# Attention by query halves, expert blocks ahead of the context transposes, and narrower relative products in the lead scores

## The chip, the cores and the metric

One core of one Trainium2 chip runs the whole program. The metric is the device time of one execution in microseconds (us). The kernel before took 1180.77 us, the median of three runs (1180.28 to 1183.42).

## The reference, cut to what matters

A transformer layer: attention with relative positions, then a mixture of experts. There are 8 batches of 512 tokens with 128 features, 16 heads of 8 dimensions, 32 experts of 64 inner features and one shared block of 128.

```python
x = L0_attn_hidden_states                          # (8, 512, 128)
h = _layernorm(x) * (1 + ca) + sa
x = x + ga * _L0_attn_ref(h, ...)
h = _layernorm(x) * (1 + cb) + sb
x = x + gb * _L0_ffn_ref(h, ...)

# attention: distances are clipped to +-128
dist = jnp.clip(arange(s)[:, None] - arange(s)[None, :], -128, 128) + 128
scores = einsum('bhqd,bhkd->bhqk', q, k) + einsum('bhqd,qkd->bhqk', q, rel_emb[dist])
attn = softmax(scores / sqrt(8)); local_ctx = attn @ v
global_attn = (elu(q) + 1) @ M / ((elu(q) + 1) @ z)     # linear attention
out = (gate * local_ctx + (1 - gate) * global_attn) @ Wo.T + bo

# experts: 8 of 32 by a grouped top-k, all computed and weighted
routed = einsum('tei,ehi->th', silu(h @ w_gate) * (h @ w_up) * combine, w_down)
shared = silu(h @ sh_gate.T) * (h @ sh_up.T) @ sh_down.T
```

## The kernel before, in words

Each engine has its own hand-written instruction list; semaphores order them. PE is TensorE, DVE VectorE, ACT ScalarE, POOL GpSimd, SP the queue that issues the transfers. For a batch b the work has two stages.

**The attention stage** (`attend`). The scores of 512 keys by 512 queries and 16 heads are cut into 64 tiles: key block `kb` (4 of 128 keys) by query group `g` (16 of 32 queries). Tile n is `kb = n // 16`, `g = n % 16`, so all queries of one key block come first. PE makes a tile in `full_scores`: eight products (line L1134), and for a near tile (key block at most one from the queries' block) sixteen products with the table of relative embeddings (L1141). For a far tile the clipped embedding is one constant per side, already added to the keys (`kst_far`). Of the 64 tiles 40 are near and 24 far. ACT takes the exponential (L610); three PSUM banks take turns. Every 8 tiles are a unit u; while the next unit is scored, PE multiplies the unit's exponentials with the values (`values`, L1157) in four quarters, one for each of the banks 4 to 7, which hold 4 heads each. The last unit's four quarters stand alone at the end. Preparation of batch b+1 (normalisation, projections, splitting keys and queries into bf16 pieces) is spread over this stage at tile numbers (TURN_H, MM_Q, MM_K and so on).

The softmax subtracts a row maximum. It is folded into the products as an extra row of `qst`, so it has to be known before the first tile. It comes from approximate "lead" scores of the batch.

**The stage between** (`after_attend`). The context is copied out of banks 4 to 7 (two by ACT at L638, two by DVE at L989), transposed by PE (`context`, L1242), divided by the softmax sums and combined with the linear attention by DVE (`combine_heads`, L956 to L960, done at `comb_done`), projected, added to x, normalised and routed. Into 18 slots k this stage weaves two other things: the experts of batch b-1 (17 blocks: gate and up products L1200 to L1202, SiLU on ACT L628, product on DVE L857, weighing on POOL L512, down product L1223), and the lead scores of batch b+1. There are 32 lead groups u of 16 queries, two in each of the slots 1 to 16: PE multiplies queries by all 512 keys (content, L1102, two row halves s) and by the relative table over all 512 keys (L1113), and DVE reduces each group of 128 x 1024 to maxima (L842). Two pairs of banks take turns, so group u+2 waits for the maxima of u. Group 0 also waits for `comb_done`, because the context's transposes use the same banks. Batch 0 has no batch before it, so its stage holds no expert blocks.

At the end of slot 17 PE transposes the 32 columns of maxima (L1122), DVE negates them (L847), and SP stores them to DRAM (L398) and, once stored, loads them into the row of `qst` (L404). The attention stage of batch b+1 waits for that (`max_in`).

On every engine a slot does `steps(3k)`, leads, `steps(3k+1)`, the expert block, `steps(3k+2)`; tables such as `PE_AT` say at which step a piece of the attention's tail stands.

Of the kernel before, what the change touches and what calls it, by code (L numbers as in the profile page):

```python
# [64 lines left out]
TAIL_BANK, OUT_BANK = 6, 4  # L65
UNIT = 8
# [9 lines left out]
PART_LINKS = (4, 3, 3, 2, 5, 0)  # L76

# [6 lines left out]
def build(nc, a, out):  # L84
    ctx = ExitStack()
    with ctx:
# [52 lines left out]
        col_max = sb("col_max", [P, 2, NL], BF16)  # L139
        max_rows = sb("max_rows", [2 * NL, P], BF16)  # L140
# [141 lines left out]
        N_MAX = 2  # L282
# [3 lines left out]
        TURN_H, MM_Q, MM_K, MM_V, EXP_NEG, MM_LIN0, MM_LIN1 = 18, 21, 26, 34, 37, 42, 48  # L286
# [4 lines left out]
        DVE_AT = dict(comb=0, hand=2, residual=11, norm=16, route=(25, 28, 31, 34, 37, 40))  # L291
        TURN_C = 52
# [20 lines left out]
        def _(sp):  # L313
# [8 lines left out]
            def load_for_output(b):  # L322
                sp.wait_ge(pv_done, ONE + NU * (b + 1))
                sp.nop(nofuse=True)
                sp.dma_start(x_res, a["x"][bass.ds(b, 1)].rearrange("o (n p) d -> p (o n) d", p=P)).then_inc(res_in, 16)
# [66 lines left out]
            def load_maxima(b):  # L392

                sp.wait_ge(max_in, ONE + 32 * b)
                sp.nop(nofuse=True)
                sp.wait_ge(max_rows_done, b + 1)
                for s in range(2):
                    sp.dma_start(max_dram[s].rearrange("a (u x) -> u a x", x=QL),  # L398
                                 max_rows[NL * s:NL * (s + 1), :].rearrange("u (a x) -> u a x", a=HP)
                                 ).then_inc(max_stored, 16)  # L400
                sp.wait_ge(max_stored, ONE + 32 * (b + 1))
                sp.nop(nofuse=True)
                for s in range(2):
                    sp.dma_start(qst[SLOT * s + MROW:SLOT * s + MROW + 1, s], max_dram[s:s + 1]).then_inc(max_in, 16)  # L404
# [30 lines left out]
            load_maxima(0)  # L435
# [5 lines left out]
            def one_batch(b, fed=None):  # L441
# [8 lines left out]
                load_maxima(b + 1)  # L450
# [114 lines left out]
        def _(act):  # L565
# [36 lines left out]
            def attend(b, prepare_next):  # L602
                for n in range(KB * NG):
                    kb, g, u = n // NG, n % NG, n // UNIT
                    if n % UNIT == 0:

                        act.wait_ge(pv_done, ONE + NU * b + max(u - 1, 0))
# [86 lines left out]
        def _(dve):  # L694
# [135 lines left out]
            def hand_over(b):  # L830

                dve.wait_ge(v_new_done, b + 1)
                dve.wait_ge(pv_done, ONE + NU * b)
# [3 lines left out]
            def lead_maxima(b, u):  # L837
                if u == 0:
                    dve.wait_ge(col_max_turned, ONE + b)
                dve.wait_ge(scores_a, ONE + NL * b + u + 1)  # L840
                pair = 2 * (u % NPAIR)
                dve.tensor_reduce(col_max[:, :, u], ps[:, pair:pair + 2, :], AX_X, ALU.max).then_inc(group_maxima, 1)  # L842

            def negate_maxima(b):
# [549 lines left out]
```

## Time and profile before

| | us |
|---|---|
| median of 3 runs | 1180.77 |
| the profiled execution | 1179.8 |
| its span, first to last instruction | 1178.0 |
| PE busy | 1049.5 (89%) |
| DVE busy | 676.7 (57%) |
| ACT busy | 485.2 (41%) |
| POOL busy | 333.7 (28%) |

The busy shares are over the whole span. The profiled execution lies 0.97 us under the median. One round of the two stages takes about 134 us and repeats six times with expert blocks in it; ahead of them stand the start and batch 0, and behind them the last batch and its own experts. The mean clock granted to TensorE was 0.949 of full speed.

### The profile page before, as it was taken

The numbers are of one execution on the slowest core, as the hardware profiler recorded it, in microseconds if no ns is written. First come the engines' busy times: TensorE is split into PE (matmuls) and PEld (weight loads), VectorE is DVE, ScalarE is ACT, GpSimd is POOL, SyncE is SP. The second block draws the span as 40 slices with busy tenths as digits, with TensorE's granted clock in tenths as the row PEclk, the third lists the DMA queues.
The fourth block names the chain that finished last, engine by engine and source line by source line (L and its number), as shares of the span: only waits on it lengthen the run. The fifth ranks groups of instructions, "written<-read, shape, count | busy, mean of one in ns | idle before, by whom it ended". The sixth has DMA issues, their size and how long they took to land. (4 is left out here: it accounts for less than half of the span.)

```text
span 1178.0 us, 33097 instructions
## 1 busy us (share of the span) xinstructions
PE 1049.5 (89%) x14468; PEld 655.1 (56%) x14468; DVE 676.7 (57%) x1274; ACT 485.2 (41%) x788; POOL 333.7 (28%) x233
## 2 busy tenths in 40 slices
PE   4658976998989999899989999899989989899978
PEld 2216732775557654675457745675447745676545
DVE  5892559346865288454865288553875288503522
ACT  2105620663236531573227622564227522464312
POOL 4410500141323233051323233061323223001524
PEclk8658989899999999899999999999999999899989
DMA  5940431044402352044511443043611444002232
GB/s 116 279 147 17 146 115 30 12 160 123 147 25 81 127 147 82 22 148 114 159 35 44 153 135 105 21 145 99 167 45 34 152 130 121 12 3 83 73 92 71
DMA packets 88447, 115.44 MB, mean 98 GB/s; under 512 B 21824, under 2 KB 66752, under 8 KB 83776
## 3 DMA queue, kind: packets, MB, share of 16 engines
q1 hardware_dynamic: 88304, 113.33, 32.5%
q8 instruction: 114, 1.87, 0.6%
q14 instruction: 29, 0.24, 0.1%
HBM read 78.04 MB, written 35.26 MB: 96 GB/s over the span
## 5 line engine op out<-in xcount | busy, mean ns | idle before, releaser
L610 ACT ACTIVATE probs<-ps 128x512 f32<-128x512 f32 x512 | 294.2, 600 | 168.7 <-PE ps L1141 140.3
L842 DVE TENSOR_REDUCE col_max<-ps 128x2 bf16<-128x1024 f32 x256 | 301.5, 1226 | 66.3 <-PE ps L1113 66.3
L512 POOL TENSOR_TENSOR probs<-probs,spread 128x512 f32<-128x512 f32 x128 | 164.3, 1283 | 473.8 <-DVE probs L857 454.8
L628 ACT ACTIVATE probs<-ps 128x512 f32<-128x512 f32 x136 | 81.5, 600 | 320.8 <-PE ps L1202 319.1
L1141 PE MATMUL ps<-qrel,rel 128*128 128x32 bf16 x5120 | 210.8, 194 | 0.0
L1141 PEld LDWEIGHTS ps<-qrel,rel 128*128 128x128 bf16 x5120 | 181.9, 102 | 0.0
L1157 PE MATMUL ps<-probs,v_ones 128*32 128x256 f32 x2048 | 158.7, 390 | 2.5 <-ACT probs L610 1.5
L1134 PE MATMUL ps<-qst,kst 128*128 128x64 bf16 x2560 | 134.7, 198 | 22.6 <-DMA qst<-max_rows_by_slot 20.2
L1134 PEld LDWEIGHTS ps<-qst,kst 128*128 128x128 bf16 x2560 | 102.0, 101 | 83.2 <-issue 50.8
L1102 PE MATMUL ps<-k_pc,content_op 64*128 64x512 bf16 x512 | 92.7, 409 | 57.0 <-DVE col_max L842 39.1
L1223 PE MATMUL ps<-probs,wd 128*128 128x512 f32 x272 | 138.1, 595 | 0.0
L857 DVE TENSOR_TENSOR probs<-ps,probs 128x512 f32<-128x512 f32 x136 | 93.1, 685 | 40.1 <-PE ps L1202 37.2
L1102 PEld LDWEIGHTS ps<-k_pc,content_op 64*128 64x128 bf16 x512 | 21.0, 94 | 139.0 <-issue 138.7
L989 DVE COPY probs<-ps 128x512 f32<-128x512 f32 x16 | 10.3, 686 | 146.6 <-PE ps L1157 146.6
L1113 PE MATMUL ps<-rel_lead,rel_op 64*64 64x512 bf16 x1024 | 94.3, 422 | 0.0
L1200 PE MATMUL ps<-h_hi,wg_lo 128*128 128x512 f32 x136 | 75.0, 552 | 0.9 <-issue 0.9
L1134 PEld LDWEIGHTS ps<-qst,kst_far 128*128 128x128 bf16 x1536 | 53.9, 98 | 38.2 <-ACT probs L610 25.4
L499 POOL TENSOR_TENSOR rel_op<-lead,ownb 128x1024 bf16<-128x1024 bf16 x32 | 59.9, 1900 | 41.8 <-DMA lead<-q_lead_rows 41.8
L491 POOL TENSOR_TENSOR content_op<-q_pc,ownb 128x1024 bf16<-128x1024 bf16 x32 | 65.8, 2083 | 10.0 <-DVE q_pc L779 10.0
L1134 PE MATMUL ps<-qst,kst_far 128*128 128x64 bf16 x1536 | 66.4, 194 | 0.6
L1200 PE MATMUL ps<-h_hi,wu_lo 128*128 128x512 f32 x136 | 55.1, 405 | 9.9 <-DVE probs L857 9.8
L1223 PEld LDWEIGHTS ps<-probs,wd 128*128 128x128 f32 x272 | 51.1, 190 | 16.1 <-issue 4.8
(154 smaller groups left out, 1078.1 us busy)
## 6 DMA issues: line engine op xcount, KB each, us to landing
spread<-combine_rows SPq DMA_DIRECT2D x256, 128.0 KB, 3.2
qrel<-q_rows SPq DMA_DIRECT2D x32, 384.0 KB
qst<-q_rows SPq DMA_DIRECT2D x16, 384.0 KB
kst<-k_rows SPq DMA_DIRECT2D x16, 384.0 KB
kst_far<-k_rows SPq DMA_DIRECT2D x16, 384.0 KB
q_rows<-q_pc SPq DMA_DIRECT2D x8, 384.0 KB, 2.9
k_rows<-k_pc SPq DMA_DIRECT2D x8, 384.0 KB, 2.9
q_rows<-q_even SPq DMA_DIRECT2D x8, 384.0 KB, 3.2
```

The costliest lines, as they stand in the source:

```text
L512: pool.tensor_tensor(inner[:, n % NINNER, :], gated[:, n % NGATED, :], spread[:, n % NSPREAD, :], ALU.mult).then_inc(inner_done, 1)
L610: act.activation(probs[:, u % 2, :, q0:q0 + QG], bank[n % NT].rearrange("p (h q) -> p h q", q=QG), ACT.Exp, scale=SCORE_SCALE).then_inc(ex ...
L628: act.activation(silu_g[:, n % 2, :], bank[4], ACT.Silu).then_inc(silu_done, 1)
L842: dve.tensor_reduce(col_max[:, :, u], ps[:, pair:pair + 2, :], AX_X, ALU.max).then_inc(group_maxima, 1)
L857: dve.tensor_tensor(gated[:, n % NGATED, :], bank[5], silu_g[:, n % 2, :], ALU.mult).then_inc(gated_done, 1)
L1102: pe.matmul(bank[pair + s], content_op[rows, 2 * u:2 * u + 2].rearrange("p c a i -> p (c a i)"), k_pc[rows, 0, :], start=True, stop=False, ...
L1113: last = pe.matmul(ps[SLOT * c:SLOT * (c + 1), pair + s, :], rel_op[rows, j].rearrange("p a i -> p (a i)"), rel_lead[rows, t0:t0 + S], sta ...
L1134: last = pe.matmul(dst.rearrange("p (s a q) -> p a s q", s=2, a=HP)[:, hp], cut(keys[:, hp, :], kb), qst[:, :, hp, QG * g:QG * (g + 1)], s ...
L1141: last = pe.matmul(by_query[:, :, j:j + 2], rel[:, t0:t0 + P], qrel[:, :, q0:q0 + 2], start=False, stop=(j == QG - 2), skip_group_check=True)
L1157: last = pe.matmul(ps[32 * j:32 * (j + 1), 4 + c, QU * half:QU * (half + 1)], v_ones[:, kb, VP * (4 * c + j):VP * (4 * c + j) + 32], probs ...
L1200: pe.matmul(dst, w_lo, h2_hi[:], start=True, stop=False)
L1223: pe.matmul(bank[7], wd[:, n, :], src, start=(n == 0), stop=(n == BLK)).then_inc(down_mm, 1)
```

## The change

Four things change.

1. `tile_of` puts the tiles of queries 0 to 255 first (all four key blocks), then those of queries 256 to 511. Tile numbers of three pieces of preparation move (MM_LIN0, MM_LIN1, TURN_C).
2. The maxima go in two lots of 16 groups. Lot 0 is transposed after slot 9 and negated in slot 10, lot 1 at the end as before. The attention stage waits for lot 0 at its start and for lot 1 at tile 32. They are stored and loaded by half rows, four transfers a lot.
3. `pv_done` now counts each quarter of the values, so that banks 4 to 7 are copied one after another (4 and 6 by ACT, 5 and 7 by DVE). In slots 0 and 1 PE and DVE put the expert block first: block 0 ahead of the context's transposes, block 1 ahead of the first leads. DVE's `combine_heads` moves from step 0 to step 2.
4. A lead group's relative product covers only the near key blocks, `near_columns`: 256 of 512 columns for the groups 0 to 7 and 24 to 31, and 384 for the groups 8 to 23. The content product is cut at the same place: near columns with `k_pc`, the rest with `far_pc`, the keys with the clipped embedding added.

In the diff the first `after_attend` is ACT's (DVE's does the same with c in (1, 3)), the slot loop behind it DVE's, and the last one PE's.

```diff
+def tile_of(n):
+    half, rest = divmod(n, KB * NG // 2)
+    return rest // UNIT, half * UNIT + rest % UNIT
+def near_columns(u):
+    qb = u * QL // P
+    return P * max(qb - 1, 0), P * min(qb + 2, KB)
-        TURN_H, MM_Q, MM_K, MM_V, EXP_NEG, MM_LIN0, MM_LIN1 = 18, 21, 26, 34, 37, 42, 48
+        TURN_H, MM_Q, MM_K, MM_V, EXP_NEG, MM_LIN0, MM_LIN1 = 18, 21, 26, 34, 37, 50, 54
-        TURN_C = 52
+        TURN_C = 58
-        TURN_AT = len(LEADS)
+        TURN_AT = (9, len(LEADS))
+        LEADS_FIRST = 2
...
                 load_stacks(b + 1, fed)
-                load_maxima(b + 1)
+                load_maxima(b + 1, 0)
+                load_maxima(b + 1, 1)
...
             def after_attend(b, feed, maxima_next):
-                act.wait_ge(pv_done, ONE + NU * (b + 1))
-                for c in range(2):
+                for c in (0, 2):
+                    act.wait_ge(pv_done, ONE + 4 * NU * (b + 1) - 3 + c)
                     act.copy(ctx_t[:, c, :], bank[4 + c]).then_inc(ctx_copied_a, 1)
...
                 for k in range(SLOTS):
                     n = k - FIRST_BLOCK
                     steps(3 * k)
+                    if k < LEADS_FIRST and feed and 0 <= n <= BLK:
+                        gate_block(b - 1, n)
+                    if maxima_next and k == TURN_AT[0] + 1:
+                        negate_maxima(b + 1, 0)
...
             def lead_scores(b, us, far=True):
+                        lo, hi = near_columns(u) if far else (0, S)
-                        pe.matmul(bank[pair + s],
+                        pe.matmul(ps[:, pair + s, lo:hi],
                                   content_op[rows, 2 * u:2 * u + 2].rearrange("p c a i -> p (c a i)"),
-                                  k_pc[rows, 0, :], start=True, stop=False, tile_position=(SLOT * s, 0),
+                                  k_pc[rows, 0, lo:hi], start=True, stop=False, tile_position=(SLOT * s, 0),
+                    for s in range(2 if far else 0):
+                        columns = slice(0, lo) if lo > 0 else slice(hi, S)
+                        pe.matmul(ps[:, pair + s, columns],
+                                  far_pc[rows, 0, columns], start=False, stop=True, tile_position=(SLOT * s, 0),
...
-                                             rel_lead[rows, t0:t0 + S], start=False, stop=True,
+                                             rel_lead[rows, t0 + lo:t0 + hi], start=False, stop=True,
...
             def attend(b, prepare_next, fed=None):
-                pe.wait_ge(max_in, ONE + 16 * N_MAX * (b + 1))
+                pe.wait_ge(max_in, ONE + 32 * (2 * b + 1))
                 for n in range(KB * NG):
+                    if n == KB * NG // 2:
+                        pe.wait_ge(max_in, ONE + 32 * (2 * b + 2))
...
                 for k in range(SLOTS):
                     n = k - FIRST_BLOCK
-                    steps(3 * k)
...
-                    steps(3 * k + 1)
+                    if k >= LEADS_FIRST:
+                        steps(3 * k)
+                        leads_of(k)
+                        steps(3 * k + 1)
                     if feed and 0 <= n <= BLK:
+                        if n == 0:
+                            pe.wait_ge(ctx_copied_a, 2 * b + 1)
+                            pe.nop(nofuse=True)
                         gate_block(b - 1, n)
+                        if n == 0:
+                            pe.wait_ge(ctx_copied_v, 2 * b + 1)
                         up_block(b - 1, n)
+                    if k < LEADS_FIRST:
+                        steps(3 * k)
+                        steps(3 * k + 1)
+                    if k < LEADS_FIRST:
+                        leads_of(k)
...
+                    if maxima_next and k == TURN_AT[0]:
+                        pe.wait_ge(sigmoid_done, b + 1)
+                        turn_col_max(b + 1, 0)
```

PE's list of the kernel before, from the last values of an attention stage on. The transposes of the context are `ident,probs` x16, an expert block the six products with `wg` and `wu`, the leads `content_op` and `rel_op`, and `ident,probs` x4 the transposes of the combined context.

```order
L1157 MATMUL ps<-probs,v_ones 32x256 x20
L1242 MATMUL ps<-ident,probs 128x128 x16
L1200 MATMUL ps<-h_hi,wg_lo 128x512
L1201 MATMUL ps<-h_lo,wg_hi 128x512
L1202 MATMUL ps<-h_hi,wg_hi 128x512
L1200 MATMUL ps<-h_hi,wu_lo 128x512
L1201 MATMUL ps<-h_lo,wu_hi 128x512
L1202 MATMUL ps<-h_hi,wu_hi 128x512
L1102 MATMUL ps<-k_pc,content_op 128x512 x4
L1113 MATMUL ps<-rel_lead,rel_op 64x512 x8
```

The same engine with the change, from the transposes of the context on (block 0 now stands ahead of them).

```order
L1283 MATMUL ps<-ident,probs 128x128 x16
L1241 MATMUL ps<-h_hi,wg_lo 128x512
L1242 MATMUL ps<-h_lo,wg_hi 128x512
L1243 MATMUL ps<-h_hi,wg_hi 128x512
L1241 MATMUL ps<-h_hi,wu_lo 128x512
L1242 MATMUL ps<-h_lo,wu_hi 128x512
L1243 MATMUL ps<-h_hi,wu_hi 128x512
L1133 MATMUL ps<-k_pc,content_op 128x256 x2
L1140 MATMUL ps<-far_pc,content_op 128x256 x2
L1133 MATMUL ps<-k_pc,content_op 128x256 x2
L1140 MATMUL ps<-far_pc,content_op 128x256 x2
L1152 MATMUL ps<-rel_lead,rel_op 64x256 x8
```

The block between the transposes and the leads is now block 1, and the leads' content products are in four pieces instead of two, with half the columns in each product of this slot.

DVE's list with the change from the copies out of the banks on: L876 is the product of an expert block, L975 to L979 the combination, L851 the hand-over of the values, L859 the maxima.

```order
L1008 COPY probs<-ps 128x512 x2
L876 TENSOR_TENSOR probs<-ps,probs 128x512
L975 RECIPROCAL den_inv<-ps 128x64
L976 TENSOR_SCALAR den_inv<-den_inv,gate 128x64
L977 TENSOR_TENSOR probs<-ps,den_inv 128x512
L979 TENSOR_TENSOR probs<-probs,linear_even 128x512
L851 COPY v_ones<-x_pre 128x4x16x8
L876 TENSOR_TENSOR probs<-ps,probs 128x512
L859 TENSOR_REDUCE col_max<-ps 128x2 x4
```

Before, the two L876 stood behind the combination and behind the first two maxima; the combination came directly behind the copies.

## Rows read from the trace of the kernel before

**Rows 1.** Busy time by stage: busy us (instructions) of each engine, PE clock, DMA share, GB/s

```profile
612.10:674.50 62.40, 61.55 (x1436) 45.97 (x1436) 26.76 (x83) 41.83 (x71) 18.68 (x11) 0.97 0.30 96
674.50:746.30 71.80, 65.50 (x372) 33.91 (x373) 56.56 (x74) 18.24 (x27) 21.46 (x17) 1.00 0.37 104
...
880.40:942.40 62.00, 60.97 (x1436) 45.38 (x1436) 26.12 (x83) 41.83 (x71) 18.68 (x11) 1.00 0.30 97
```

**Rows 2.** Waits of the whole span: who waited for whom, us in total, times, longest

```profile
PE ps L1134 <- DMA qst<-max_rows_by_slot: 20.2, 8, 4.6
```

**Rows 3.** Timeline, end of a stage: start, us, engine, line, operation [idle before]

```profile
607.39 0.24 PE L1122 MATMUL ps<-identb,col_max 128*64 128x128 bf16 x1
...
608.33 0.69 DVE L873 TENSOR_TENSOR h_lo<-probs,h_hi 128x512 fp32r<-128x512 f32 x1
...
609.53 0.66 PE L1042 MATMUL ps<-ident,probs 128*128 128x128 f32 x4 [0.84 <-ACT probs L633]
...
612.13 0.41 PE L1134 MATMUL ps<-qst,kst 128*128 128x64 bf16 x8 [1.94 <-DMA qst<-max_rows_by_slot]
```

**Rows 4.** Timeline, the same place behind batch 0, without expert blocks

```profile
204.90 0.69 DVE L873 TENSOR_TENSOR h_lo<-probs,h_hi 128x512 fp32r<-128x512 f32 x1
...
208.53 0.61 PE L1134 MATMUL ps<-qst,kst 128*128 128x64 bf16 x8 [4.32 <-DMA qst<-max_rows_by_slot]
```

**Rows 5.** Timeline, the first attention stage's first products

```profile
93.95 0.61 PE L1134 MATMUL ps<-qst,kst 128*128 128x64 bf16 x8 [4.55 <-DMA qst<-max_rows_by_slot]
```

**Rows 6.** Timeline, from the last values to the second leads

```profile
671.80 2.69 PE L1157 MATMUL ps<-probs,v_ones 128*32 128x256 f32 x40
...
676.06 1.94 PE L1242 MATMUL ps<-ident,probs 128*128 128x128 f32 x16 [1.57 <-DVE probs L989]
...
680.55 0.61 PE L1102 MATMUL ps<-k_pc,content_op 64*128 64x512 bf16 x4 [1.15 <-DVE probs L960]
...
681.63 2.36 DVE L842 TENSOR_REDUCE col_max<-ps 128x2 bf16<-128x1024 f32 x2 [0.28 <-PE ps L1113]
...
683.68 0.84 PE L1102 MATMUL ps<-k_pc,content_op 64*128 64x512 bf16 x4
```

**Rows 7.** Timeline, one late slot

```profile
730.14 0.61 PE L1102 MATMUL ps<-k_pc,content_op 64*128 64x512 bf16 x4
...
730.67 0.63 PE L1113 MATMUL ps<-rel_lead,rel_op 64*64 64x512 bf16 x8
731.14 2.36 DVE L842 TENSOR_REDUCE col_max<-ps 128x2 bf16<-128x1024 f32 x2 [0.59 <-PE ps L1113]
...
731.23 0.50 PE L1200 MATMUL ps<-h_hi,wg_lo 128*128 128x512 f32 x1
...
731.57 0.39 PE L1201 MATMUL ps<-h_lo,wg_hi 128*128 128x512 f32 x1
...
731.80 0.40 PE L1202 MATMUL ps<-h_hi,wg_hi 128*128 128x512 f32 x1
...
733.68 0.60 PE L1102 MATMUL ps<-k_pc,content_op 64*128 64x512 bf16 x4
```

**Rows 8.** Groups by line of the whole span: the leads' weight loads

```profile
L1102 PEld LDWEIGHTS ps<-k_pc,content_op 64*128 64x128 bf16 x512 | 21.0, 94 | 139.0 <-issue 138.7
```

**Rows 9.** Timeline, attention stage at the key projection and the first far tiles

```profile
638.55 1.15 ACT L590 COPY q_lead<-q_pc 128x512 bf16<-128x512 bf16 x1
...
639.09 0.64 PE L1134 MATMUL ps<-qst,kst_far 128*128 128x64 bf16 x16
...
639.59 2.56 ACT L610 ACTIVATE probs<-ps 128x512 f32<-128x512 f32 x5
639.66 0.64 PE L1157 MATMUL ps<-probs,v_ones 128*32 128x256 f32 x8
640.26 0.89 PE L1134 MATMUL ps<-qst,kst_far 128*128 128x64 bf16 x16
641.08 0.64 PE L1157 MATMUL ps<-probs,v_ones 128*32 128x256 f32 x8
```

More of the change, by code:

```diff
@@ L65 @@
 TAIL_BANK, OUT_BANK = 6, 4
+MAX_BANK = (TAIL_BANK, 3)
 UNIT = 8
@@ L434, in _ @@
             load_stacks(0)
-            load_maxima(0)
+            load_maxima(0, 0)
+            load_maxima(0, 1)
             def first_spreads(f):
@@ L986, in after_attend @@
                 batch_columns(mod_post, 2, 5, b)
-                dve.wait_ge(pv_done, ONE + NU * (b + 1))
-                for c in range(2, 4):
+                for c in (1, 3):
+                    dve.wait_ge(pv_done, ONE + 4 * NU * (b + 1) - 3 + c)
                     dve.tensor_copy(ctx_t[:, c, :], bank[4 + c]).then_inc(ctx_copied_v, 1)
@@ L995, in after_attend @@
                             lead_maxima(b + 1, u)
-                    if maxima_next and k == TURN_AT:
-                        negate_maxima(b + 1)
+                    if maxima_next and k == TURN_AT[1]:
+                        negate_maxima(b + 1, 1)
                     steps(3 * k + 1)
-                    if feed and 0 <= n <= BLK:
+                    if k >= LEADS_FIRST and feed and 0 <= n <= BLK:
                         gate_block(b - 1, n)
@@ L1074, in linear_half, with lead_scores @@
                 last.then_inc(linear_mm, 1)
-            def lead_scores(b, us):
+            def lead_scores(b, us, far=True):
                 for u in us:
+                    if far and u == (0 if b > 0 else LINEAR_AT + 1):
+                        pe.wait_ge(far_pieces_done, ONE + b + 1)
+                        pe.nop(nofuse=True)
                     if u % (NL // N_OPS) == 0:
@@ L1107, in lead_scores @@
                     pair = 2 * (u % NPAIR)
+                    lo, hi = near_columns(u) if far else (0, S)
                     for c in range(2):
@@ L1112, in lead_scores, with turn_col_max @@
                             rows = slice(SLOT * s, SLOT * (s + 1))
-                            last = pe.matmul(ps[SLOT * c:SLOT * (c + 1), pair + s, :],
+                            last = pe.matmul(ps[SLOT * c:SLOT * (c + 1), pair + s, lo:hi],
                                              rel_op[rows, j].rearrange("p a i -> p (a i)"),
-                                             rel_lead[rows, t0:t0 + S], start=False, stop=True,
+                                             rel_lead[rows, t0 + lo:t0 + hi], start=False, stop=True,
                                              tile_position=(SLOT * s, SLOT * c), skip_group_check=True)
                     last.then_inc(scores_a, 1)
-            def turn_col_max(b):
-                pe.wait_ge(group_maxima, NL * (b + 1))
+            def turn_col_max(b, half):
+                pe.wait_ge(group_maxima, NL * b + NL // 2 * (half + 1))
                 pe.nop(nofuse=True)
-                pe.transpose(bank[0].bitcast(BF16)[0:2 * NL, 0:P], col_max[:].rearrange("p s u -> p (s u)"),
-                             identb[:]).then_inc(col_max_turned, 1)
+                pe.transpose(bank[MAX_BANK[half]].bitcast(BF16)[0:NL, 0:P],
+                             col_max[:, half].rearrange("p s u -> p (s u)"), identb[:]).then_inc(col_max_turned, 1)
             def full_scores(b, n):
-                kb, g = n // NG, n % NG
+                kb, g = tile_of(n)
                 dst = bank[n % NT]
@@ L1145, in values @@
             def values(b, u, quarters, fed):
-                kb, half = u // 2, u % 2
+                half, kb = u // KB, u % KB
                 if u == 0 and 0 in quarters:
@@ L1310, in _ @@
             for u in range(NL):
-                lead_scores(0, [u])
+                lead_scores(0, [u], far=(u > LINEAR_AT))
                 if u == LINEAR_AT:
```

80 lines of the change are left out of this document (47 added, 33 removed).

## The prediction

> **What bounds the kernel now.** I read the table of busy time by stage first. PE is busy 61.6 of 62.4 us in an attention stage and 65.5 of 71.8 in the stage between, where DVE has 56.6 [rows 1]. So PE bounds nearly everything, and a change is worth what it takes from PE's list or from PE's waits. Next come the waits: the tile scores waited 20.2 us in 8 places for the maxima's transfer [rows 2]. In the start and behind batch 0 no expert block stands between the leads, and DVE with 1.18 us a group (2.36 for two, rows 7) sets the pace there. The timelines then show the three places where the change acts: the end of a stage [rows 3 to 5], its beginning [rows 6], a slot in its middle [rows 7], and the far tiles [rows 9].
>
> **Part 1, maxima in two lots.** Between the transposes of maxima (607.39) and the first tile (612.13) lie negation, store and load. PE filled that with the end of the experts, until its output transposes ended at 610.19, and then waited 1.94 us [rows 3]. Behind batch 0 and in the start nothing fills it: 4.32 and 4.55 us [rows 4, 5]. The other six make 20.2 - 8.9 = 11.3. With the change lot 0 is transposed seven slots earlier, and a slot is 3.54 us (730.14 to 733.68, rows 7), so it is there 25 us ahead. SP reaches its store once the expert rows up to block 15 are asked for, around slot 12, still five slots ahead. What is late next is DVE's split of h2: it ends at 609.02, before PE is free, so the six gaps go whole. Behind batch 0 it ends at 205.59, while PE is free at 204.21, so 1.4 us stay and 2.9 go [rows 4]. Sum: 11.3 + 2.9 + 4.55 = 18.8 us, between 14 (if a new wait of 0.6 us stands in each place) and 20.2. Lot 1 lands about when the one lot did, plus nothing; tile 32 starts some 30 us into the stage, so its wait is hidden.
>
> It costs one more transpose on PE in slot 9, 0.24 us [rows 3], on PE's path in six stages: 1.4. DVE's second negation hides in its wait of 0.59 us in a full slot [rows 7], but not where DVE sets the pace (start and batch 0): 0.2 each. Together 1.8 lost.
>
> **Part 2, the order around the context.** PE waited 1.57 us for the copies and 1.15 for the combination [rows 6]; it looks as if 2.7 us a stage were to be had. I follow the chain. Values end at 674.49; (671.80 + 2.69), and now only the last bank's copy of 0.7 us follows. But PE first does block 0, which in this trace is 1.5 us (six products at 0.23 apart and a first at 0.34, rows 7), so the transposes start when they did, at about 676.0. `comb_done` comes from them through DVE, unchanged, just ahead of the leads at 680.55. The first leads start there as before. What moved is block 1: it lies ahead of them, so PE reaches the second leads 1.5 us earlier. These wait, though: their second half needs the maxima of group 1, which DVE ends at 683.99 (681.63 + 2.36). Already before, this product took 0.84 us instead of 0.61 because it waited for that [rows 6]. DVE's own work ahead of its first maxima is again one block product, the combination and the hand-over. So PE's gain becomes a wait for DVE in slot 2, and the second leads end when they did. I take 0 for the six stages. Behind batch 0 there is no block to put first: the transposes start 0.6 us earlier. In the last stage there are no leads, so the gain should survive: 1.2 us of the 1.57 and the gap at the combination. Sum 1.8; ends 0 and 16 (2.7 x 6).
>
> **Part 3, narrower relative products.** In a full slot two groups take 0.53 us for the content products (two sets of two side by side) and 0.56 for the relative ones (two sets of four) [rows 7]. 512 columns alone take 0.23 us (731.57 to 731.80), so a set is its columns plus 0.03 to 0.05. For 256 columns a relative set falls by 0.115, two sets by 0.23. The content sets become four with the same columns in all; each new one adds the fixed 0.03, so 0.06. That is 0.17 a slot for the eight outer slots (groups 0 to 7 and 24 to 31). For the middle eight 384 columns save 2 x 0.058 = 0.115; against it stand 0.06 and the short far set: its 128 columns last 0.058 us, but the next weights take 0.094 to load [rows 8], which shows 0.04 uncovered, twice. I take 0.02. A stage: 8 x 0.17 + 8 x 0.02 = 1.5; six stages 9.1 us. DVE keeps up, as it waited 0.59 us in each such slot [rows 7]. Where DVE sets the pace (start, batch 0) nothing is won. Neither the far product nor a 256-column set stands in this trace. Ends: +15 (only the columns count: 0.115 x 2 x 8 + 0.058 x 2 x 8 = 2.8, less a bit for early slots that wait), and a loss when a far set costs what a full one does, worked out as rival D.
>
> The Trainium skill ("TensorE: Matmul & The Clock Gate", section "Part 3: Packing small matmuls — row/col tiling") says that a weight load overlaps running products only if it goes to other rows of the array. This is rival C. Measured here it does not hold for 512 columns: were each load bare, a set would be 0.23 + 0.094, and it is 0.27.
>
> **Part 4, queries in halves.** The stage has the same 64 tiles. But sixteen far tiles (24 to 39) now stand in a row, where eight did. With its quarter of values a pair of far tiles is 1.14 us on PE (0.57 for the tiles, 639.09 to 639.66, and as much for the values), and ACT needs 1.02 for two exponentials (2.56 for 5, rows 9); near tiles leave ACT far more room. Into this row fall ACT's key bias and `copy_lead` (tile 26, 1.15 us for the copy alone). Before, they fell on the last two near tiles and PE lost 0.25 us behind them (640.26 to 641.08 is 0.82 where 0.57 is usual). Now ACT starts with no room: with three banks I get 0.55 lost, so 0.3 more in seven stages, 2.1 us. The other way goes the clock: the stage from 612.10 ran at a mean granted 0.97 and took 62.4, that from 880.40 at 1.00 and took 62.0 [rows 1]. The fall to 1.2 GHz followed PE's waits at the stage's start, which now shrink by half. Five stages could give 0.4 each; I take half, 1.0. Together 1.1 lost, between 5 lost (the whole 0.8 of one ACT delay in seven stages) and 2 won.
>
> **The sum.** 18.8 - 1.8 + 1.8 + 9.1 - 1.1 = 26.8 us. Span 1178.0 - 26.8 = 1151.2; the execution lies 1.8 around its span (1179.8), so 1153.0; the median of the runs is 0.97 above this execution, so 1154.0.
>
> **Rivals.**
> A: part 2 does pay. DVE's combination or maxima come earlier than I think, because copies and SiLU overlap better, and PE keeps 1.5 us a stage: 9 us more, 1145. For it: PE idles 2.7 us there [rows 6]. Against: the second leads waited for DVE already.
> B: the maxima's wait goes, and another takes its place. ACT falls behind in the long row of far tiles by its whole key bias and copy (1.7 us) in seven stages, beyond the 0.3 I charge: 1.4 x 7 = 10 more, 1164. For it: ACT needs 1.02 of each 1.14 us, so a delay is caught up only over many tiles. Against: PE's key projection at the same place and three banks give ACT room.
> C: weight loads of the new content sets are bare. 6 stages x 32 groups x 0.094 = 18 us more than the sum has, 1172. For it: nothing here is as short as these sets.
> D, the slower side: a far set costs a full set and the gap at the switch from the content to the relative shape. Price 0.27 + 0.08 = 0.35 us a group over 192 groups = 67 us, less the 0.03 x 192 = 5.8 already in the sum: 1154 + 61 = 1215. It decides from 0.17 us a group on: there the loss eats the 26.8 (0.17 x 192 = 32.6, less 5.8). For it: no product with split columns in one accumulation stands in the trace. Against: tile scores run eight products of 64 columns, each with its own weights, in 0.41 us in all [rows 3], so short products do not cost full ones.
>
> **How the numbers follow.** A measurement of this kernel tells about 0.3%, 3.5 us, from no change. Forecast 0.65, A 0.13, B 0.11, C 0.06, D 0.05. The likeliest case alone runs from 1149 to 1159: parts 1 and 3 at 15 to 20 and 6 to 12. The range reaches to A and B, 1144 to 1166; it leaves out C, D and tails. All but D are faster by over 3.5 us; some of D's weight lies at small prices that end near no change: faster 0.94, same 0.02, slower 0.04.
>
> **What would show it.** The tile scores' wait for the maxima falls from 20.2 to near 0, with 1.4 us behind batch 0 for `h2_split`. The stage between loses 1.9 (gap) plus about 1.3 us, from 71.8 to near 68.6. The gap before the context's transposes is gone, but the second leads show a wait of over 1 us for DVE maxima in slot 2. A late slot is 3.37 us in place of 3.54, a middle one 3.52. Attention stages stay at 62 to 63 us with PE held up around tiles 28 to 32. I am wrong if a late slot is longer than before (C, D), if attention stages are over 63.5 (B), or if the second leads end a microsecond earlier after the values (A).

## The result, and the profile after

| | before | after |
|---|---|---|
| median of 4 runs (lowest to highest), us | 1180.69 (1180.28 to 1183.42) | 1150.43 (1147.44 to 1151.62) |
| span of the profiled execution, us | 1178.0 | 1148.8 |
| first tile product of batch 0 | 93.95 | 92.26 |
| first tile of batch 0 to first tile of batch 1 | 114.58 | 115.00 |
| first tile of batch 1 to first tile of batch 7 | 805.68 | 780.69 |
| from there to the end of the span | 163.8 | 160.9 |

The ratio is 0.9735, 95% interval 0.9712 to 0.9759. Of the 29.2 us between the spans the six repeated stage pairs give 25.0, the last stages 2.9 and the start 1.7; the stage behind batch 0 gives nothing (-0.4).

Busy time by stage of the kernel after, batch 4 (the columns of [rows 1]):

```profile
598.70:660.80 62.10, 60.90 (x1439) 45.42 (x1436) 28.55 (x85) 42.73 (x73) 19.37 (x11) 1.00 0.27 87
660.80:728.40 67.60, 63.01 (x439) 36.40 (x437) 55.58 (x73) 17.37 (x26) 21.44 (x17) 1.00 0.41 120
```

The attention stage stays, and the stage between is 67.6 us where it was 71.8 [rows 1]. PE's waits, of the whole span:

```profile
PE ps L1173 <- ACT probs L627: 6.7, 14, 0.6
...
PE ps L1173 <- DMA qst<-max_rows_by_slot: 5.0, 1, 5.0
```

Of eight waits for the maxima's transfer, 20.2 us [rows 2], one is left: the start's. The end of a stage, timeline of the kernel after, against [rows 3]:

```profile
596.06 0.23 PE L1161 MATMUL ps<-identb,col_max 128*32 128x128 bf16 x1
...
596.64 0.79 SPq L412 DMA_DIRECT2D max_rows_by_slot<-max_rows  x2
596.98 0.69 DVE L892 TENSOR_TENSOR h_lo<-probs,h_hi 128x512 fp32r<-128x512 f32 x1
...
598.19 0.66 PE L1067 MATMUL ps<-ident,probs 128*128 128x128 f32 x4 [0.84 <-ACT probs L650]
...
598.68 0.40 PE L1173 MATMUL ps<-qst,kst 128*128 128x64 bf16 x8
```

Lot 1 is stored at 596.64, and the tiles start at 598.68 without waiting for it, directly behind the output transposes. In [rows 3] they waited 1.94 us.

The start did not go that way. Timeline of the kernel after:

```profile
68.89 0.85 SPq L412 DMA_DIRECT2D max_rows_by_slot<-max_rows  x2
...
89.67 1.30 SPq L418 DMA_DIRECT2D qst<-max_rows_by_slot  x2
...
92.26 0.61 PE L1173 MATMUL ps<-qst,kst 128*128 128x64 bf16 x8 [4.99 <-DMA qst<-max_rows_by_slot]
```

Lot 0's store is issued at 68.89, behind all the stack transfers of batch 0 (L388 to L398), and its load waits for it until 89.67. DVE had the lot ready at 68.60, 19 us before PE was free for the first tile (92.26 - 4.99 = 87.27), and PE waited 4.99 us all the same, where it was 4.55 before [rows 5]. So the 1.7 us that the start gave do not come from this wait: PE was free 2.1 us earlier than before (89.40), and no run shows why.

### The profile page after: what moved, and what is told of

Read it like the earlier page. It is cut to its first block and busy times, and to the rows that moved or that the text cites. A ratio compares the mean times of both kernels' runs of the same rounds, so it can differ in the third digit from the quotient of the medians.

```text
span 1148.8 us, 34185 instructions
## 1 busy us (share of the span) xinstructions
PE 1038.7 (90%) x14962; PEld 670.5 (58%) x14962; DVE 689.2 (60%) x1282; ACT 485.7 (42%) x788; POOL 338.8 (29%) x233
## 5 line engine op out<-in xcount | busy, mean ns | idle before, releaser
L859 DVE TENSOR_REDUCE col_max<-ps 128x2 bf16<-128x1024 f32 x256 | 302.9, 1227 | 60.5 <-PE ps L1152 59.2
L1173 PE MATMUL ps<-qst,kst 128*128 128x64 bf16 x2560 | 130.3, 195 | 10.2 <-DMA qst<-max_rows_by_slot 5.0
L1173 PEld LDWEIGHTS ps<-qst,kst 128*128 128x128 bf16 x2560 | 99.3, 99 | 62.4 <-issue 48.1
L1133 PE MATMUL ps<-k_pc,content_op 64*128 64x384 bf16 (+2 forms) x512 | 82.4, 341 | 53.8 <-DVE col_max L859 36.5
L876 DVE TENSOR_TENSOR probs<-ps,probs 128x512 f32<-128x512 f32 x136 | 93.1, 684 | 49.8 <-PE ps L1243 37.5
L1133 PEld LDWEIGHTS ps<-k_pc,content_op 64*128 64x128 bf16 x512 | 27.7, 95 | 134.2 <-issue 130.1
L1152 PE MATMUL ps<-rel_lead,rel_op 64*64 64x384 bf16 (+2 forms) x1024 | 77.5, 356 | 0.0
L508 POOL TENSOR_TENSOR content_op<-q_pc,ownb 128x1024 bf16<-128x1024 bf16 x32 | 69.3, 2191 | 9.6 <-DVE q_pc L796 9.6
L1140 PE MATMUL ps<-far_pc,content_op 64*128 64x128 bf16 (+1 forms) x486 | 64.3, 264 | 0.0
```

The lines of the kernel that those rows point to most:

```text
L859: dve.tensor_reduce(col_max[:, u // (NL // 2), :, u % (NL // 2)], ps[:, pair:pair + 2, :], AX_X, ALU.max).then_inc(group_maxima, 1)
L876: dve.tensor_tensor(gated[:, n % NGATED, :], bank[5], silu_g[:, n % 2, :], ALU.mult).then_inc(gated_done, 1)
L1133: pe.matmul(ps[:, pair + s, lo:hi], content_op[rows, 2 * u:2 * u + 2].rearrange("p c a i -> p (c a i)"), k_pc[rows, 0, lo:hi], start=True, ...
L1152: last = pe.matmul(ps[SLOT * c:SLOT * (c + 1), pair + s, lo:hi], rel_op[rows, j].rearrange("p a i -> p (a i)"), rel_lead[rows, t0 + lo:t0 ...
L1173: last = pe.matmul(dst.rearrange("p (s a q) -> p a s q", s=2, a=HP)[:, hp], cut(keys[:, hp, :], kb), qst[:, :, hp, QG * g:QG * (g + 1)], s ...
```

## The experiments

**Is it the lots?** The kernel after, with the attention stage waiting for both lots ahead of its first tile:

```diff
-                pe.wait_ge(max_in, ONE + 32 * (2 * b + 1))
+                pe.wait_ge(max_in, ONE + 32 * (2 * b + 2))
```

> All of the change, but the attention stage waits for both lots of maxima at its start. Theory T (the wait was PE's own idle time, and taking it away is worth all of it): the gap of 1.9 us returns in six stages (2.1 each with the overlap of the first tile), behind batch 0 the stage starts about 3 us later, in the start about 4.6 us, because lot 1 is stored and loaded only behind lot 0: 20 us more than the changed kernel, near 1171. Rival R (the gap would be filled by another wait anyway, so that the gain of the changed kernel came from elsewhere): under 5 us more, below 1156.

Measured: 1181.9 us, ratio 0.9993 (0.9972 to 1.0013). The whole gain was gone, though narrow leads and quartered copies were still in. The waits for the transfer are 29.9 us (10.3 in the start, 5.0 behind batch 0, 2.3 in each other stage but one of 3.1), 25 more than after. The other part is the clock: it fell at the start of six attention stages and also in slots 1 and 2 of four stages between (423.2, 556.3, 689.4 and 826.0 us), for 1.5 to 2.5 us each. Busy time of this run in one such fall, PE at work for all of it:

```profile
556.30:559.70 3.40, 3.40 (x18) 2.15 (x18) 2.36 (x2) 0.60 (x1) 0.00 (x0) 0.50 0.53 154
```

So the lots matter most, but this run overprices them: the two transfers in a row land later than the one did (2.3 against 1.9), and neither theory had these falls in slots 1 and 2, so that both missed the total.

**Is the new order worth anything?** The old place of the leads and the old step (0 in place of 2) of DVE's combination, all else as in after:

```diff
-        DVE_AT = dict(comb=2, ...
+        DVE_AT = dict(comb=0, ...
-        LEADS_FIRST = 2
+        LEADS_FIRST = 0
```

> All of the change, but slots 0 and 1 in the old order (context transposes ahead of block 0, leads ahead of block 1, DVE's combination directly behind the copies). Theory T (the second leads wait for DVE's maxima, so the order is worth nearly nothing in the six middle stages): at most 0.4 us a stage and 1.5 in the last, 2 to 4 us more, 1152 to 1154. Rival A of the prediction (PE's idle time was really won): 1.5 us a stage or more, 9 to 12 us more, above 1159.

Measured: 1146.49 us, ratio 0.9716 (0.969 to 0.9742): 4 us less than after by the medians, 2 by the ratios, whose intervals overlap. Both theories had expected more time, not less. The stages tell the two apart: each of the six is 67.17 us in place of 67.61, and the one stage behind batch 1 also lacks the fall of the clock that after has there (69.22 us). The last values are followed by 101.00 us of PE's work in place of 100.32, but the other runs that keep the new order in the last stage have 99.5 to 101.15, so nothing can be told of the order there. The beginning of a stage, first in the timeline of the kernel after:

```profile
660.75 0.50 PE L1241 MATMUL ps<-h_hi,wg_lo 128*128 128x512 f32 x1
...
662.25 1.91 PE L1283 MATMUL ps<-ident,probs 128*128 128x128 f32 x16
...
666.72 0.28 PE L1133 MATMUL ps<-k_pc,content_op 64*128 64x256 bf16 x2 [1.15 <-DVE probs L979]
...
669.06 0.28 PE L1133 MATMUL ps<-k_pc,content_op 64*128 64x256 bf16 x2 [0.80 <-DVE col_max L859]
...
670.19 0.29 PE L1133 MATMUL ps<-k_pc,content_op 64*128 64x256 bf16 x2 [0.74 <-DVE col_max L859]
```

Then in that of this run:

```profile
658.13 1.94 PE L1283 MATMUL ps<-ident,probs 128*128 128x128 f32 x16 [0.97 <-DVE probs L1008]
...
662.62 0.29 PE L1133 MATMUL ps<-k_pc,content_op 64*128 64x256 bf16 x2 [1.14 <-DVE probs L979]
...
666.10 0.28 PE L1133 MATMUL ps<-k_pc,content_op 64*128 64x256 bf16 x2 [0.17 <-DVE col_max L859]
```

The chain is context transposes, DVE's combination, first leads, maxima, second leads. With the new order block 0 (662.25 - 660.75 = 1.50 us) stands ahead of it; with the old one PE waits 0.97 us for the copies, which are quick now that they follow values by quarters. The whole chain starts 0.46 us later, and PE gives that back in slots 1 and 2: its waits are 1.15 + 0.80 + 0.74 = 2.69 us, against 0.97 + 1.14 + 0.17 = 2.28. The quarters alone brought the first leads from 6.06 to 5.46 us behind the values: 0.6 us a stage.

**Both at once.** Old order and the wait for both lots (the two diffs above together):

> The attention stage waits for both lots at its start (as in the first experiment), and slots 0 and 1 are in the old order. Theory O (the new order gathers PE's waits into slots 1 and 2, and with the wait at the stage's start the clock falls there too, 1.5 us a time): without the new order no fall of the clock in the stages between, which take 69.5 to 70 us with the gap in place of 71.6, near 1171. Rival P (the falls come with the wait at the stage's start and not with the order): falls at the same places, 1178 or more.

Measured: 1172.86 us, ratio 0.9934 (0.9912 to 0.9957), under the first run by 9 us (medians) or 7 (ratios). The six stages between are 69.63 to 69.86 us, 10.0 us less in sum than in the first run, with no fall of the clock in slots 1 and 2. The attention stages behind them are 4.0 us longer in sum: the fall at their start lasts 6.8 us in five of six, where it lasted 3.4 us in four of six. The difference in slots 1 and 2 shows a second price of the new order. In the profiled executions of the seven kernels with it (after and six runs), 13 of 42 such stages had a fall to 1.2 GHz in slots 1 and 2, worth 1.5 to 2.7 us; in the six kernels of this document that have the other changes and the old order, none of 36. The cause inside the order is not shown. The waits in slots 1 and 2 are longer with it, but they are as long in the 29 stages without a fall as in the 13 with one, and the kernel before has waits of 1.57 and 1.15 us at the same place [rows 6] and no fall there in any of its six stages.

**The leads' width.** All leads 512 columns wide again, in all stages; then in the stage behind batch 0 alone:

```diff
+                far = False                      # in lead_scores, ahead of the products
```
```diff
-                            lead_scores(b + 1, [u])
+                            lead_scores(b + 1, [u], far=False)
```

> All of the change, but content and relative products of every lead group over all 512 columns as before. Theory T: the six middle stages lose 1.7 to 1.9 us each, 10 to 11 together, and the stage behind batch 0 wins 3 back because PE is busier there and keeps 2.4 GHz: 7 to 8 us more, near 1158. Rival N (the narrower products are worth the 1.5 us a stage of the prediction and have no part in the slower stage behind batch 0): 9 us more, near 1159.5, with that stage unchanged at 51.7 us from the last values to the last maxima.

> All of the change, but the leads of the stage behind batch 0 (no expert blocks in it) over all 512 columns; the six others stay narrow. Theory T (with narrow products PE does too little there, its clock stays at 1.2 GHz for 41 us, and DVE waits for it): the clock is back at 2.4 GHz for most of the stage and the stage is 3 us shorter, 1147.5. Rival N (the stage is longer for another reason, the earlier start or the later hand-over): no difference, 1150.5.

Measured: 1161.85 us, ratio 0.9844 (0.9818 to 0.987), and 1149.76 us, 0.9741 (0.9708 to 0.9774). The first has 69.74 us a stage in place of 67.61, so the narrow leads are worth 2.13 us in each of six. The second differs from after by nothing that can be told. Both were to bring back 3 us behind batch 0, if the narrow products there held the clock low; neither did: the last maxima end 53.0 and 51.3 us behind the last values, where it was 48.2 before and 51.3 after. That theory fell. In the second the clock did come back for 6.8 us, from 181.8 to 188.6, and it made no difference to the end of the stage.

Where 2.13 comes from is seen in two slots. A late slot is one of the eight outer ones, whose groups have 256 near columns (groups 0 to 7 and 24 to 31); it compares with [rows 7]:

```profile
718.28 0.28 PE L1133 MATMUL ps<-k_pc,content_op 64*128 64x256 bf16 x2
...
718.40 0.27 PE L1140 MATMUL ps<-far_pc,content_op 64*128 64x256 bf16 x2
...
718.51 0.27 PE L1133 MATMUL ps<-k_pc,content_op 64*128 64x256 bf16 x2
...
718.62 0.27 PE L1140 MATMUL ps<-far_pc,content_op 64*128 64x256 bf16 x2
...
718.82 0.41 PE L1152 MATMUL ps<-rel_lead,rel_op 64*64 64x256 bf16 x8
...
719.16 0.50 PE L1241 MATMUL ps<-h_hi,wg_lo 128*128 128x512 f32 x1
719.18 2.36 DVE L859 TENSOR_REDUCE col_max<-ps 128x2 bf16<-128x1024 f32 x2 [0.39 <-PE ps L1152]
```

And a middle slot, whose groups (8 to 23) have 384:

```profile
689.94 0.34 PE L1133 MATMUL ps<-k_pc,content_op 64*128 64x384 bf16 x2
...
690.11 0.22 PE L1140 MATMUL ps<-far_pc,content_op 64*128 64x128 bf16 x2
...
690.48 0.52 PE L1152 MATMUL ps<-rel_lead,rel_op 64*64 64x384 bf16 x8
...
690.93 0.19 PEld L1241 LDWEIGHTS ps<-h_hi,wg_lo 128*128 128x128 f32 x1 [0.31 <-issue]
```

In the outer slot the sets start 0.11 us apart, so 256 columns carry hardly any fixed part, and from the first lead to the first expert product it is 0.88 us where it was 1.09 (730.14 to 731.23, rows 7). In the middle slot a 384-column set takes 0.17 us and the 128-column set behind it 0.06 (690.11 to 690.17): nothing of a weight load is exposed, and the block is 0.99 us. A late slot fell from 3.54 to 3.34 us, a middle one from 3.55 to 3.45.

**What holds the clock behind batch 0?** Busy time between 180 and 200 us, where only leads run; the tenth column is the granted clock. Before:

```profile
180.00:200.00 20.00, 13.66 (x116) 5.07 (x114) 19.66 (x18) 2.17 (x3) 0.00 (x0) 1.00 0.06 17
```

After:

```profile
180.00:200.00 20.00, 17.47 (x129) 6.15 (x129) 17.84 (x17) 0.58 (x2) 0.00 (x0) 0.50 0.08 21
```

In after PE stood at 1.2 GHz from 171.3 to 212.3 us, and DVE, which sets the pace there, was busy 17.8 us in place of 19.7. Two extra products a group over 64 rows (into a bank that nothing reads at that time):

```diff
+                            for _ in range(2):
+                                pe.matmul(bank[7], content_op[0:SLOT, 2 * u:2 * u + 2].rearrange("p c a i -> p (c a i)"),
+                                          k_pc[0:SLOT, 0, :], start=True, stop=True, tile_position=(0, 0), ...
```

> The changed kernel, and in the stage behind batch 0 each lead group is followed by two more products of 512 columns into a bank that nobody reads then. Theory C (that stage runs at the pace of DVE plus a wait for a PE at 1.2 GHz; with PE busy the clock stays at 2.4 and the stage falls from 51.3 to about 48.3 us up to the last maxima): 3 us less in spite of the added work, near 1147.5. Rival N (the stage is longer for the added transposes or the order, not for the clock): the clock rises or not, and the stage stays above 51 us.

Measured: 1167.68 us, ratio 0.988 (0.9839 to 0.992). The last maxima came 71.7 us behind the values. In the row PE never paused, and the clock stayed low for 71.7 us from 158.5 on:

```profile
180.00:200.00 20.00, 20.00 (x107) 7.20 (x103) 12.22 (x14) 2.34 (x3) 0.00 (x0) 0.50 0.03 9
```

The Trainium skill ("TensorE: Matmul & The Clock Gate", section "What's actually happening") has the array's clock follow how busy PE has been; by that this stage would have been back at 2.4 GHz. This row disagrees, and the row decides.

What was left to vary was how much of the array a product fills. One extra product a group over all 128 rows, on top of the combined version below:

```diff
+                            pe.matmul(bank[7], identb[:], k_pc[:, 0, :], start=True, stop=True)
```

> The previous kernel with one extra product of 128 rows by 128 columns by 512 columns (bf16, into a bank that nothing reads) for every group of lead products in the stage behind batch 0; its result is used by nothing. Theory F (the granted clock stays at 1.2 GHz there because all running products fill 64 rows; products over all 128 rows bring it to 2.4 GHz): the stage shows the granted clock at 1.00 for nearly its whole length, the extra products cost under 0.25 us a group, and the last maxima start about 48 to 52 us behind the last values, as in the kernel before. Rival N (the rows make no difference): the clock stays at 0.50 for most of the stage as with the extra products over 64 rows, each extra product costs 0.4 us or more, and the stage grows to over 60 us, the median to 1152 us or more.

Measured: 1141.82 us, ratio 0.9665 (0.9633 to 0.9696). Work that nothing uses made the stage 2.7 us shorter (50.53 in place of 53.21 in the version without it, whose clock was low from 167.2 to 208.2):

```profile
180.00:200.00 20.00, 16.59 (x161) 6.79 (x165) 19.68 (x20) 0.50 (x2) 0.00 (x0) 1.00 0.02 5
```

The two are level up to the fourteenth of the 32 maxima, 27.7 us behind the values in both. From there to the last DVE needs 20.9 us at 2.4 GHz and 23.6 at 1.2; the kernel before needed 20.8 and the kernel after 23.7. So the low clock accounts for nearly all of the 3.0 us by which the maxima of the kernel after come later than before.

Two controls: the same single product cut to the upper 64 rows, and two products over all rows.

```diff
-                            pe.matmul(bank[7], identb[:], k_pc[:, 0, :], start=True, stop=True)
+                            pe.matmul(bank[7], identb[0:SLOT], k_pc[0:SLOT, 0, :], start=True, stop=True,
+                                      tile_position=(0, 0), skip_group_check=True)
```
```diff
+                            for _ in range(2):
+                                pe.matmul(bank[7], identb[:], k_pc[:, 0, :], start=True, stop=True)
```

> The run with one extra product of 128 rows a group in the stage behind batch 0, with that product cut to the upper 64 rows (64 rows by 128 columns by 512 columns): the same number, order and columns, only the rows differ. Theory F (products over all 128 rows are what brought the granted clock to 2.4 GHz there): the clock stays at 0.50 for about 40 us as in the kernel after, and the last maxima come 51 us or more behind the last values. Rival G (any additional running product does it, and the two extra products a group of the earlier run failed because they kept PE from ever waiting): the clock stands at 1.00 from about 180 us on, and the last maxima come at 48.6 us.

> The run with one extra product of 128 rows a group in the stage behind batch 0, with two of them a group. Theory F: the granted clock is 1.00 there for at least as much of the stage as with one; a group then has 0.47 us more on PE than without extra products, which DVE's 1.18 us a group still covers, and the last maxima come 48.3 to 49.5 us behind the last values. Rival G (what let the clock rise was that PE still waited now and then): with more work on PE the clock stays at 0.50 as with the two extra products over 64 rows, and the last maxima come at over 60 us.

Measured: 1150.21 us, 0.9742 (0.9712 to 0.9771), with the last maxima 57.3 us behind the values; and 1143.13 us, 0.9674 (0.9654 to 0.9695), with 50.0. The first of them:

```profile
180.00:200.00 20.00, 20.00 (x123) 7.53 (x119) 15.54 (x14) 1.15 (x2) 0.00 (x0) 0.50 0.02 6
```

The second:

```profile
180.00:200.00 20.00, 19.36 (x176) 6.77 (x178) 19.27 (x18) 0.28 (x1) 0.00 (x0) 1.00 0.03 7
```

Same number, same columns, same place: 64 rows left the clock at 1.2 GHz, 128 rows brought 2.4. So in this stage the rows decided it. Two full products came out at 50.0 us, half a microsecond above the expected 49.5 and 1.4 above one product. That is not the clock: its fall at 203.1 comes behind the last maxima (202.4), and up to them it was low for 6.8 us, against 10.2 with one product. PE was busy 19.36 of the 20 us, where it was 16.59 with one. What stays open is why the kernel before ran its own 64-row leads at 2.4 GHz from 180 to 203 us, and what in the change took that away: neither the columns (the two runs on the leads' width) nor the order of the leads (the run with the old slots was low from 169.9 on) is it.

**The start.** Lot 0 negated ahead of the wide copy, its store ahead of the second half of the stack transfers:

```diff
+                    if lot and s == 0:
+                        store_maxima(b, 0)
...
-            load_stacks(0)
-            load_maxima(0, 0)
+            load_stacks(0, lot=True)
+            load_maxima(0, 0, stored=True)
```

> The changed kernel, but in the start lot 0 is negated before the table is cut and its store is issued behind the first five stack transfers, its load behind the other five. Theory S (in the start the store queued behind the stacks' 3.8 MB and landed with them at 89.5 us, so the load could only follow, and its 2.6 us stayed exposed): the first tile starts when the stacks are in, near 89.7 instead of 92.3, 2 to 3 us less, 1148. Rival: the stacks themselves end later by the time SP spends, and the first tile stays within 0.5 us of 92.3.

Measured: 1149.65 us, ratio 0.9723 (0.9679 to 0.9768). The first tile came at 88.93 in place of 92.26, 3.3 us earlier, and 2.7 of it went into one more fall of the clock in slots 1 and 2 (at 405.7). In total no difference that can be told. The start scatters, too: the six executions with the start of the kernel after (the runs that wait for both lots left out) have the first tile at 90.9 to 94.7 us, the five with the early store at 88.3 to 91.5. On average that is 2.7 us for the early store and not 3.3.

**ACT's stall in the far row.** Key projection and its copies moved ahead, into the near tiles (turn of h at tile 16, projections at 20 and 23, in place of 18, 21 and 26):

```diff
-        TURN_H, MM_Q, MM_K, ... = 18, 21, 26, ...
+        TURN_H, MM_Q, MM_K, ... = 16, 20, 23, ...
```

> The changed kernel, but turn, query and key projection stand at tiles 16, 20 and 23 instead of 18, 21 and 26, so that ACT's key bias and query copy fall ahead of the row of sixteen far tiles and not into it. Theory B (ACT late in the row costs PE 0.7 us a stage, at tiles 30 and 31): attention stages of 61.5 instead of 62.15, 4 us less over six, near 1146.5. Rival (the stall only moves: ACT enters the far row late anyway, or PE waits for the query's bias at tile 23): stages of 62.0 or more, no difference.

Measured: 1161.36 us, ratio 0.9821 (0.9783 to 0.986). Attention stages took 62.5 us in place of 62.15. The stall had only moved, from tile 30 to tile 27, and grown: PE waited for ACT there 0.96 us in place of 0.43. Four stages between had a fall in slots 1 and 2 (69.2 us in one, as in after, and 70.2 in three, in place of 67.6). The stall it was to cure, in the timelines of the kernel after:

```profile
624.31 0.69 ACT L601 ACTIVATE k_t<-ps,bk 128x512 f32<-128x512 f32 x1 [0.40 <-PE ps L1082]
624.89 1.14 ACT L607 COPY q_lead<-q_pc 128x512 bf16<-128x512 bf16 x1
625.94 4.23 ACT L627 ACTIVATE probs<-ps 128x512 f32<-128x512 f32 x8
...
626.59 0.89 PE L1173 MATMUL ps<-qst,kst_far 128*128 128x64 bf16 x16 [0.43 <-ACT probs L627]
627.41 0.64 PE L1196 MATMUL ps<-probs,v_ones 128*32 128x256 f32 x8
```

ACT runs eight exponentials without a pause to catch up, and PE loses 0.43 + 0.25 = 0.7 us once. Against an undisturbed stage before (61.98) the whole is 0.17 us longer.

**Put together.** The early store, and the old order with the old step of DVE's combination in the six stages with attention behind them (the new one in the last alone):

```diff
-                    if k >= LEADS_FIRST and feed and 0 <= n <= BLK:
+                    if k >= (0 if maxima_next else LEADS_FIRST) and feed and 0 <= n <= BLK:
```

> The kernel after with the two edits that gained by themselves put together: lot 0 of the first half is negated ahead of the wide copy and its store goes ahead of the stack transfers of batch 0, and in the six stages that have attention behind them the leads keep their old slots with the old engine for the combination (the new order stays in the last stage alone). Theory O (the new order costs 0.44 us in each of six stages, the first store 2.6 to 3.3 us, and both are independent of the clock): the stages between attentions come to 67.2 us each, the first tile of batch 0 starts at 89 us, the tail stays at 100.3 us, and the median is 1143.5 us. Rival C2 (what the start gains is given back in short falls to 1.2 GHz in the first slots of the next stages, as in the run with the early store): one or two stages come to 69 to 70.5 us and the median is 1146 to 1149 us.

Measured: 1143.57 us, ratio 0.9691 (0.9663 to 0.972), against 0.9735 of the kernel after: 5 to 7 us less (by the ratios, whose intervals just overlap, or by the medians). Six stages of 67.2 us, and no fall of the clock in any of them, so here nothing of the early start was given back to the clock:

```profile
64.32 0.85 SPq L413 DMA_DIRECT2D max_rows_by_slot<-max_rows  x2
...
76.44 0.62 SPq L424 DMA_DIRECT2D qst<-max_rows_by_slot  x1
...
88.31 0.61 PE L1178 MATMUL ps<-qst,kst 128*128 128x64 bf16 x8 [1.83 <-DMA qst<-max_rows_by_slot]
```

The load now waits 12 us for its store and lands 12 us later, behind the second half of the stacks. With the full-row product behind batch 0 the median was 1141.82, the lowest of all, but the two intervals overlap: only the stage tells them apart, and that run's first tile came only at 91.54.

## Why the prediction held in the total, and where its steps missed

Forecast 1154.0 us, range 1144 to 1166; measured 1150.43. The total is closer than the steps, and that is in part luck: the start and the stage behind batch 0 gave 2.7 and 3.7 us less than forecast, the leads and the attention stages 3.7 and 3.4 more.

| term | predicted | measured |
|---|---|---|
| gaps ahead of the tiles, six stages | 11.3 | 12.3 (with an overlap of 0.16 each) |
| start | 4.35 | 1.7 |
| behind batch 0 | 3.3 | -0.4 |
| narrow leads, six stages | 9.1 | 12.8 |
| order and quarters, six stages | 0 | 1.0 (quarters +3.6, order -2.6) |
| extra transpose | -1.4 | -1.0 (its slot is 3.61 in place of 3.45) |
| last stage | 1.2 | 1.6 (0.8 to 2.4 in the other runs with the new order there) |
| attention stages | -1.1 | +2.3 |
| a fall of the clock at 280.5 | none | -1.6 |
| sum | 26.8 | 28.7 of 29.2 |

- **The six gaps**: right, and for the reason given; tiles start directly behind the transposes.
- **The start**: the step "so it is there 25 us ahead" counted slots between maxima and use, and was applied to the start, where there are none. Lot 0 was ready 19 us ahead there all the same. What the step left out is the queue that the store stands in: the stacks' transfers stood ahead of it for 20 us (68.89 to 89.67), and the wait was 4.99 us, not 0. Put ahead of half the stacks, the store let its load go after 12 us (64.32 to 76.44). The Trainium skill ("DMA: Bandwidth & Descriptors", section "Two DMAs through the same engine are not ordered") has descriptors start in order within one queue of one DMA engine. The two traces fit that.
- **Behind batch 0**: the gap went as said (4.32 to 1.53, the rest for the split of h2). What failed is the assumption that the stage itself stays: its maxima ended 3.0 us later, at 1.2 GHz, and one product over all rows in each group, which brought 2.4 GHz, took 2.7 us off the same stage of the combined version. The prediction weighed the clock in the attention stages only.
- **The leads**: right mechanism, mis-sized term. I charged a fixed 0.03 to 0.05 us for each set; sets of 256 columns have 0.11, next to nothing above their columns, so an outer slot gave 0.20 and not 0.17. In the middle I charged 0.04 twice for weight loads that are hidden; such a slot gave 0.10 and not 0.02. The 0.02 was not even the sum of its own terms: 0.115 - 0.06 - 0.08 is a loss of 0.02, and with it the part would have come to 7.0 us and not 9.1. Rivals C and D are refuted by the same rows.
- **The order**: "the transposes start when they did" is right (1.57 before, 1.43 after), and so is the forecast wait in slot 2 (0.80 + 0.74). The step that failed is the comparison: it set block 0's 1.50 us against the old wait of 1.57, though the quartered copies of the same change cut that wait to 0.97. The order by itself costs 0.44 us a stage, and rival A is refuted.
- **Attention**: ACT's stall is there, at tiles 28 to 30, but costs 0.17 us net and not 0.3. The clock gave more than I took: with the gaps gone no fall is left at the start of stages 2 to 7; before, these falls cost 1.8 us in four of them together and 1.35 in the last. Rival B is refuted.

## What to carry to other kernels

When two edits attack the same wait, price the second against the wait that the first leaves. When a transfer is made early, look at what stands in its queue, not only at when its data are ready. And filling a wait on the engine that bounds is worth nothing if the chain behind the wait starts later for it: measure to the end of the chain.

## What the runs showed of the hardware

- Behind batch 0 the clock did not follow PE's busy time: 20.00 of 20.00 us busy over 64 rows at 0.50, 13.66 busy over 64 rows at 1.00 before, 16.59 busy at 1.00 with one product over 128 rows in each group.
- With expert blocks ahead of transposes and leads in slots 0 and 1 (waits of 1.15, 0.80 and 0.74 us in slots 1 and 2), 13 of 42 stages had a short fall to 1.2 GHz, worth 1.5 to 2.7 us each; with the old order (waits of 0.97, 1.15 and 0.17 us) none of 36 had. The waits alone are not shown to be the cause: the kernel before waits 1.57 and 1.15 us there and has no such fall. Small edits elsewhere changed which stages had them, so one such kernel's total says little about an edit worth under 3 us; the stages have to be read one by one.
- A small store issued behind all the stack transfers took 20 to 23 us until its load could go (68.89 to 89.67 us in the kernel after, and alike in seven other executions); behind half of them 12 to 13 us in five executions. In the kernel before it was issued at 89.75, when the traffic had fallen to 8 GB/s, and took 2.1 us.
